# Two graph attention layers on one core: layer two's table made inside layer one's loop

## The chip, the cores and the metric

One core of a Trainium2 chip runs the whole program; the other cores are idle. The metric is device time in microseconds (us), from launch to end, for one call with fixed inputs.

## The reference

A recommender: two graph attention (GAT) layers over 12,500 services with 200,000 random edges and one self-loop for each node, then a dense layer. Cut to what matters here:

```python
h = (x @ W).reshape(N, heads, Fout)
e = leaky_relu(a_s[src] + a_d[dst])
ex = exp(e - segment_max(e, dst)[dst])
alpha = ex / (segment_sum(ex, dst)[dst] + 1e-16)
out = segment_sum(h[src] * alpha, dst) + bias
g = gat_conv(service_emb, src, dst, W1, ..., heads=2)
g = elu(g)
g = gat_conv(g, src, dst, W2, ..., heads=1)
y = concatenate([user_emb[user_idx], g[context_idx]]) @ fc_w + fc_b
```

Layer two is needed only for the nodes that `context_idx` asks for, and those are few.

## The kernel before

**Sort.** The edges and self-loops, 212,500 keys, are sorted by target node. After that a *tile* is 128 successive edges, 64 tiles are a *group* of layer one, and there are 26 groups. A group's edges end at a little over 480 successive nodes.

**Layer one** (`sum_messages`). Five engines run loops of their own, held together by semaphores. For each group POOL issues 64 indirect DMAs (L1103), one for a tile, each of which fetches 128 rows of `table1` (64 inputs, a one, four scores) into one half of `fetched`; there are two halves, so POOL works one group ahead, and starts a group once PE has read the last tile of the group two before it (`summed`). When all 64 have landed, PE turns the scores (L1129), DVE makes the group's weights with scans and small steps (L1196 to L1261), ACT takes the exponentials (L1168, L1169). Then a loop over the 64 tiles: DVE makes the tile's one-hot matrix, weighted (L1288), PE multiplies it with the fetched rows (L1150, 256 columns in float32, which the trace shows as two instructions), DVE adds the 65 x 256 sums to the accumulator `acc` at the tile's first node (L1270). Four PSUM banks (`SLOTS`) let PE run a little behind. Row 64 of `acc` holds each node's sum of weights, for the division.

**Between the layers** (`update_nodes`, a block of its own). After the last group SP brings the 25,600 sums of weights into a tile of 128 rows, DVE inverts them (L1407), and they go back to DRAM. Then, for 25 chunks of 512 nodes: POOL brings the chunk's inverses, spread over 64 partitions for each head (L1367); PE multiplies `acc` with W1 (L1389); DVE divides (L1421) and takes the part below zero (L1426); ACT does Relu and Exp (L1446, L1447); DVE joins the two to the ELU (L1414); PE multiplies with W2 and the two attention vectors (L1382); ACT copies the rows (L1439, L1440); SP stores them to `table2` (L1467). Three slots keep several chunks in flight.

**Layer two.** `index_asked` (a block) unpacks the edges of asked nodes (L714 on); if more than four groups of 32 tiles are asked for, it goes on in a branch. `sum_messages` then runs four groups of 32 tiles, and a second branch for the rest. `finish_nodes` divides, and `dense_layer` multiplies.

What sets the order is the program's text, engine by engine; a block ends with a barrier of all engines.

Of the kernel before, what the change touches and what calls it, by code (L numbers as in the profile page):

```python
# [23 lines left out]
F32 = mybir.dt.float32  # L24
# [47 lines left out]
GRANULE = 4  # L72
ROWS2 = 32
# [53 lines left out]
def weights_and_sort(nc, dram, keep):  # L127


    with ExitStack() as stack:  # L130
# [126 lines left out]
        def _(pool):  # L257
# [15 lines left out]
            mine.then(g.memset(keep["w1z"][:, :, :], 0.0))  # L273
            pool.sem_inc(zeroed, 1)
# [378 lines left out]
def index_asked(nc, dram, keep):  # L653

    with ExitStack() as stack:
        m = Mem(nc, stack, "index2")
        more = m.sbuf("more", [P, SHIFTS * GRANULE], I32)
        code = m.sbuf("code", [P, SHIFTS * GRANULE], I32)  # L660
        codes = m.sbuf("codes", [P, SHIFTS * GRANULE])
        row_bits = m.sbuf("row_bits", [P, P], I32)
        need_bits = m.sbuf("need_bits", [P, P], I32)
        count_bits = m.sbuf("count_bits", [P, P], I32)
        row = m.sbuf("row", [P, P])
        need = m.sbuf("need", [P, P])
        until = m.sbuf("until", [P, P])
        place = m.sbuf("place", [P, P])
        loop = m.sbuf("loop", [P, P])
        first = m.sbuf("first", [P, 1])  # L670
        marks = m.sbuf("marks", [P, 3, P], BF16)
        turned = m.psum("turned", [P, 2, P])
        turned_first = m.psum("turned_first", [1, P])

        more_in = m.sem("more_in")
        step = m.sem("step")
        indexed = m.sem("indexed")
        turned_all = m.sem("turned_all")
        copied = m.sem("copied")
        marks_in = m.sem("marks_in")  # L680
        block = stack.enter_context(nc.Block())
        groups_in = P // ROWS2
        own = slice(GRANULE, GRANULE + P)

        def each_batch(eng):
            groups = eng.value_load(keep["asked_groups"][0:1, 0:1], min_val=1, max_val=GROUPS2)
            yield 0
            with only_if(eng, groups_in, groups):
                yield from range(1, BATCHES2)

        @block.sync
        def _(sp):
            flat = dram["granules"].tensor
            for b in each_batch(sp):
                if b:
                    sp.wait_ge(copied, b)
                    sp.dma_start(more[:, :], bass.AP(tensor=flat, offset=b * P * P - GRANULE,
                                                     ap=[[P, P], [1, SHIFTS * GRANULE]])).then_inc(more_in, 16)
                sp.wait_ge(indexed, b + 1)
                for h in range(groups_in):  # L700
                    sp.dma_start(keep["marks2"][:, :, b * groups_in + h, :], marks[h * ROWS2:(h + 1) * ROWS2, :, :]
                                 ).then_inc(marks_in, 16)
                sp.wait_ge(marks_in, 16 * groups_in * (b + 1))

        @block.vector
        def _(dve):
            v = nc.vector
            mine = Steps(dve, step)
            for b in each_batch(dve):
                if b:  # L710
                    dve.wait_ge(more_in, 16 * b)
                    dve.wait_ge(marks_in, 16 * groups_in * b)
                keys = more if b else keep["keys2"]
                mine.did(v.tensor_scalar(code[:, :], keys[:, :], NODE_BITS, FIELD << 1 | 1,  # L714
                                         ALU.logical_shift_right, ALU.bitwise_and))
                mine.did(v.tensor_scalar(row_bits[:, :], keys[:, own], FIELD, None, ALU.bitwise_and))
                mine.settle()
                mine.did(v.tensor_copy(codes[:, :], code[:, :]))
                mine.did(v.tensor_scalar(need_bits[:, :], code[:, own], 1, None, ALU.bitwise_and))
                mine.did(v.tensor_scalar(count_bits[:, :], code[:, own], 1, None, ALU.logical_shift_right))  # L720
                mine.did(v.tensor_copy(row[:, :], row_bits[:, :]))
                mine.settle()
                mine.did(v.tensor_copy(need[:, :], need_bits[:, :]))
                mine.did(v.tensor_copy(until[:, :], count_bits[:, :]))
                mine.did(v.tensor_tensor(marks[:, 0, :], codes[:, own], codes[:, GRANULE - 1:GRANULE + P - 1],
                                         ALU.not_equal))
                mine.did(v.tensor_tensor(marks[:, 1, ::-1], codes[:, own], codes[:, GRANULE + 1:GRANULE + P + 1],
                                         ALU.not_equal))
                mine.settle()
                mine.did(v.tensor_tensor(first[:, :], until[:, 0:1], need[:, 0:1], ALU.subtract))  # L730
                mine.did(v.tensor_tensor(loop[:, :], marks[:, 0, :], need[:, :], ALU.mult))
                mine.settle()
                mine.did(v.scalar_tensor_tensor(out=place[:, :], in0=until[:, :], scalar=first[:, 0:1], in1=need[:, :],
                                                op0=ALU.subtract, op1=ALU.mult))
                mine.did(v.tensor_scalar(marks[:, 2, :], loop[:, :], -NEG, NEG, ALU.mult, ALU.add))
                mine.did(v.tensor_scalar(marks[:, 0:2, :], marks[:, 0:2, :], NEG, None, ALU.mult))
                mine.settle()
                mine.then(v.tensor_scalar(place[:, :], place[:, :], -1.0, None, ALU.add))
                dve.sem_inc(indexed, 1)
                dve.wait_ge(turned_all, b + 1)  # L740
                tiles = slice(b * P, (b + 1) * P)
                mine.did(v.tensor_copy(keep["rows"][:, tiles], turned[:, 0, :]))
                mine.did(v.tensor_copy(keep["places"][:, tiles], turned[:, 1, :]))
                mine.then(v.tensor_copy(keep["window"][0:1, tiles], turned_first[:, :]))
                dve.sem_inc(copied, 1)

        @block.tensor
        def _(pe):
            for b in each_batch(pe):
                pe.wait_ge(indexed, b + 1)  # L750
                if b:
                    pe.wait_ge(copied, b)
                nc.tensor.transpose(turned[:, 0, :], row[:, :], keep["ident"][:, :])
                nc.tensor.transpose(turned[:, 1, :], place[:, :], keep["ident"][:, :])
                nc.tensor.transpose(turned_first[:, :], first[:, :], keep["ident"][:, :]).then_inc(turned_all, 1)
# [10 lines left out]
def choose_granules(nc, dram, keep, m, scratch, ps_free, marked, clear):  # L766
# [20 lines left out]
    granule = m.sbuf("granule", [P, per])  # L787
    granules_until = m.sbuf("granules_until", [P, per])
    centred = m.sbuf("centred", [P, per], BF16)
    spare = m.sbuf("spare", [P, 2, per], BF16)  # L790
# [11 lines left out]
    ps_choose = m.psum("ps_choose", [P, 512])  # L802
# [44 lines left out]
    def tensor(pe):  # L847
# [7 lines left out]
        nc.tensor.matmul(ps_totals[:, 1:2], keep["ones"][:, :], granules_until[:, per - 1:per], start=True, stop=True  # L855
# [23 lines left out]
    def vector(dve):  # L879
# [18 lines left out]
        mine.did(v.memset(line[:, 2, :], 0.0))  # L898
        dve.wait_ge(turned, 1)
# [17 lines left out]
        mine.did(v.tensor_reduce(granule[:, :], need.rearrange("p (g e) -> p g e", e=GRANULE), AX.X, ALU.max))  # L917
        mine.settle()
        mine.did(v.tensor_scalar(packed, code, NODE_BITS, None, ALU.logical_shift_left))
        mine.then(v.tensor_scalar(granule[:, :], granule[:, :], few[:, 0:1], None, ALU.subtract))  # L920
        mine.did(v.tensor_tensor(packed, packed, row, ALU.bitwise_or))
        mine.did(v.tensor_tensor_scan(granules_until[:, :], granule[:, :], granule[:, :], 0.0, ALU.add, ALU.max))
# [3 lines left out]
        mine.did(v.tensor_scalar(centred[:, :], granules_until[:, :], -float(centre), None, ALU.add))  # L926
# [83 lines left out]
def each_group(eng, per, most, always, count, body, apart=False):  # L1010

    def run(first, end):
        if apart and end == most:
            with eng.Fori(first // per, end // per - 1) as i:
                body(i)
            body(end // per - 1, last=True)
        else:
            with eng.Fori(first // per, end // per) as i:  # L1020
                body(i)

    run(0, always)
    if always < most:
        groups = eng.value_load(count, min_val=1, max_val=most)
        with only_if(eng, always, groups):
            run(always, most)


def sum_messages(nc, table, keep, marks, acc, heads, stage, rows, groups_most, always, count=None, meanwhile=None):  # L1030

    with ExitStack() as stack:
        m = Mem(nc, stack, stage)
# [57 lines left out]
        def _(pool):  # L1094
# [14 lines left out]
            if meanwhile:  # L1109
                meanwhile["fetch"](pool)  # L1110
# [740 lines left out]
```

## Time and profile before

| | |
|---|---|
| runs, us | 3583.16 median (3580.51 to 3583.24) |
| profiled execution, us | 3583.83 |
| its span, first to last instruction, us | 3582.1 |
| mean granted clock of TensorE | 0.758 |
| busy: PE, DVE, POOL, ACT, us | 2048.6, 2461.9, 1908.1, 158.7 |

The profile is of one execution. Its page has the busy time of each engine and groups of instructions by line; the trace behind it answers for a stretch, a line or an engine. PE is TensorE, DVE VectorE, ACT ScalarE, POOL GpSimd, SP the engine that only issues DMAs here. Busy time alone doesn't tell what bounds a stage: an engine may be busy for three quarters of it and still be waited for at no point. "Idle before" names what ended an engine's idle time; "issue" is time in which it waited for nothing that the profile shows.

### The profile page before, as it was taken

Reading aid. Unit: us, or ns where it says so; the run is one execution under the profiler, and the core shown is the slowest. Engines: PE = TensorE matmul, PEld = TensorE weight load, DVE = VectorE, ACT = ScalarE, POOL = GpSimd, SP = SyncE. Lnnn points to the kernel's source line nnn. Section 1 sums busy time; section 2 is a strip of 40 time slices with the busy share of each in tenths; the row PEclk is TensorE's granted clock in tenths of the full one; section 3 lists DMA queues with packets and bytes.
Section 4 is the critical chain, followed back from the end, with each engine's and each line's share of the span. In section 5 each row is a group of like instructions: output and inputs, shape, how many; then the busy total and the mean of one; then the engine's idle time right before and its main releaser. Section 6 shows DMA issues by size and latency. Waiting matters only on the chain. (4 is left out here: it accounts for less than half of the span.)

```text
span 3582.1 us, 34385 instructions
## 1 busy us (share of the span) xinstructions
PE 2048.6 (57%) x7324; PEld 1078.4 (30%) x7325; DVE 2461.9 (69%) x5963; ACT 158.7 (4%) x436; POOL 1908.1 (53%) x2007
## 2 busy tenths in 40 slices
PE   1221115655555555655555656555589234999999
PEld 1211101211112222211122222111135113888887
DVE  9999987776667777766767777766663345555554
ACT  0000002000000000000000000000003000100000
POOL 1410067777777777777777777777731572400000
PEclk6555556787777888777778787877775566999999
DMA  2100021111111111111111111111112114855544
GB/s 91 40 0 0 0 72 28 29 29 29 29 29 29 29 29 29 29 29 29 29 29 29 29 29 29 29 29 29 24 42 67 28 27 126 205 229 231 235 193 187
DMA packets 110722, 217.87 MB, mean 61 GB/s; under 512 B 61810, under 2 KB 65202, under 8 KB 97998
## 3 DMA queue, kind: packets, MB, share of 16 engines
q0 software_dynamic: 64416, 72.05, 11.1%
q1 hardware_dynamic: 44312, 127.39, 9.3%
q10 hardware_dynamic: 1808, 16.64, 1.2%
q14 instruction: 154, 1.26, 0.1%
q8 instruction: 32, 0.52, 0.1%
HBM read 101.20 MB, written 113.26 MB: 60 GB/s over the span
## 5 line engine op out<-in xcount | busy, mean ns | idle before, releaser
L1103 POOL DMA_INDIRECT layer_fetched<-table,layer_rows_now x1792 | 1723.4, 962 | 595.5 <-issue 541.4
L1150 PE MATMUL layer_ps_sum<-layer_onehot,layer_fetched 128*65 128x256 f32 (+1 forms) x3584 | 1168.2, 424 | 262.2 <-DVE layer_onehot L1288 158.0
L1288 DVE SCALAR_TENSOR_TENSOR layer_onehot<-layer_ps_weights,layer_places_now,layer_weights_now 128x256 f32<-128x256 f32 (+1 forms) x1792 | 823.9, 463 | 44.3 <-issue 43.3
L1270 DVE TENSOR_TENSOR graph_acc<-graph_acc,layer_ps_sum 65x256 f32 (+1 forms) x1792 | 711.5, 397 | 33.0 <-PE layer_ps_sum L1150 14.8
L1150 PEld LDWEIGHTS layer_ps_sum<-layer_onehot,layer_fetched 128*65 128x65 f32 x3584 | 401.6, 147 | 1018.6 <-DVE layer_onehot L1288 982.1
L1677 DVE TENSOR_TENSOR dense_results<-dense_ps,dense_fc_b 128x500 f32<-128x500 f32 x400 | 271.3, 678 | 251.4 <-PE dense_ps L1732 251.4
L1732 PE MATMUL dense_ps<-dense_w_high,dense_x_low 128*128 128x500 f32 x800 | 312.2, 390 | 0.1
L1732 PE MATMUL dense_ps<-dense_w_high,dense_x_high 128*128 128x500 f32 x800 | 311.5, 389 | 0.0
L1732 PE MATMUL dense_ps<-dense_w_low,dense_x_high 128*128 128x500 f32 x800 | 311.4, 389 | 0.0
L1129 PE MATMUL layer_ps_scores<-all_ident,layer_fetched 128*64 128x128 f32 (+1 forms) x112 | 29.5, 413 | 481.1 <-DMA layer_fetched<-table,layer_rows_now 481.1
L1200 DVE TENSOR_TENSOR layer_own_loop<-layer_ps_scores,graph_marks 64x256 f32<-64x256 f32 (+1 forms) x30 | 11.9, 398 | 384.3 <-PE layer_ps_scores L1129 384.3
L1129 PEld LDWEIGHTS layer_ps_scores<-all_ident,layer_fetched 128*64 128x64 f32 (+1 forms) x112 | 14.8, 158 | 495.1 <-issue 493.3
L1732 PEld LDWEIGHTS dense_ps<-dense_w_low,dense_x_high 128*128 128x128 f32 x800 | 150.8, 189 | 30.8
L1732 PEld LDWEIGHTS dense_ps<-dense_w_high,dense_x_low 128*128 128x128 f32 x800 | 150.6, 188 | 31.1 <-DVE dense_x_low L1664 0.5
L1732 PEld LDWEIGHTS dense_ps<-dense_w_high,dense_x_high 128*128 128x128 f32 x800 | 150.8, 188 | 30.4
L383 PE MATMUL sort_turned<-all_ident,sort_key_a 128*128 128x128 f32 x112 | 25.4, 420 | 221.9 <-DVE sort_key_a L525 221.9
L835 POOL IOTA layer_wanted<- 128x34 f32 x1 | 0.2, 178 | 269.8 <-POOLq L130 269.8
L286 POOL DMA_INDIRECT all_ranks<-rank_of,sort_idx x48 | 54.3, 1132 | 126.8 <-DMA rank_of<-sort_rank 112.5
L1143 PE MATMUL layer_ps_weights<-all_ident,layer_weight 64*128 64x64 f32 (+1 forms) x56 | 12.7, 321 | 160.3 <-ACT layer_weight L1169 160.3
L1168 ACT ACTIVATE layer_factor<-layer_old 1x2 f32<-1x2 f32 (+1 forms) x30 | 6.1, 203 | 2150.0 <-DVEq L1262 2150.0
L1389 PE MATMUL update_ps_sums<-graph_acc,all_w1z 65*128 (+1 forms) x100 | 91.6, 1072 | 8.4 <-DVE update_mean L1421 7.3
L383 PEld LDWEIGHTS sort_turned<-all_ident,sort_key_a 128*128 128x128 f32 x112 | 22.9, 226 | 224.1 <-DVE sort_key_a L525 224.1
(295 smaller groups left out, 1682.1 us busy)
## 6 DMA issues: line engine op xcount, KB each, us to landing
out<-dense_results SPq DMA_DIRECT2D x80, 1250.0 KB, 4.4
layer_fetched<-table,layer_rows_now POOLq DMA_INDIRECT x1792, 2.4
dense_raw<-in_L_rec_fc_w ACTq DMA_DIRECT2D x4, 2500.0 KB, 12.4
update_inverse<-inverses POOLq DMA_DIRECT2D x50, 128.0 KB, 2.8
dense_fc_b<-in_L_rec_fc_b ACTq DMA_DIRECT2D x5, 1250.0 KB, 13.0
table<-sort_table SPq DMA_DIRECT2D x1, 3369.1 KB
table<-update_rows SPq DMA_DIRECT2D x25, 134.0 KB, 2.7
sort_nodes<-in_L_rec_service_emb SPq DMA_DIRECT2D x1, 3125.0 KB
```

The source lines that it names most:

```text
L286: nc.gpsimd.indirect_dma_start(keep["ranks"][:, c:c + 1], None, dram["rank_of"], bass.IndirectOffsetOnAxis(ap=idx[:, c:c + 1], axis=0)).th ...
L383: last = nc.tensor.transpose(out, inp, ident[:, :])
L1103: nc.gpsimd.indirect_dma_start(fetched[:, r, :], None, table, bass.IndirectOffsetOnAxis(ap=rows_now[:, r:r + 1], axis=0)).then_inc(landed[ ...
L1129: t = nc.tensor.transpose(ps_scores[:, c, :], fetched[:, tiles, LOADS + c], ident[:, :])
L1143: nc.tensor.transpose(turned_weights[:, h, :], weight[:, h, :], ident[0:rows, 0:rows])
L1150: nc.tensor.matmul(ps_sum[r % SLOTS][0:LOADS, 0:heads * P], fetched[:, half * rows + r, 0:LOADS], onehot[:, r % SLOTS].rearrange("p h c -> ...
L1200: mine.did(v.tensor_tensor(own_loop[:, :, :], ps_scores[:, heads:both, :], marks[:, 2, bass.ds(group, 1), :].to_broadcast([rows, heads, P] ...
L1270: v.tensor_tensor(to, to, ps_sum[q % SLOTS][0:LOADS, 0:heads * P].rearrange("p (h c) -> p h c", h=heads), ALU.add).then_inc(added, 1)
L1288: v.scalar_tensor_tensor(out=onehot[:, r % SLOTS, :, :], in0=lane_close.unsqueeze(1).to_broadcast([P, heads, P]), scalar=places_now[:, r:r ...
L1389: t = nc.tensor.matmul(ps_sums[slot_of[j]][:, :], keep["w1z"][:, h, :], acc[:, h, bass.ds(i * size, size)], start=(h == 0), stop=(h == HEA ...
L1677: v.tensor_tensor(results[:, t % ring, piece(s)], ps[s][:, 0:cols], fc_b[:, slot, piece(s)], ALU.add).then_inc(biased, 1)
L1732: q = nc.tensor.matmul(ps[s][:, 0:cols], a[:, k, own], b[:, slot, k, piece(s)], start=(n == 0), stop=(n == len(terms) - 1))
```

## The change

`update_nodes` is gone. `node_updates` has its steps as small functions, and layer one's loop calls them: from group 3 on, each group also makes the 512 rows of the chunk three groups behind it, so 23 of the 25 chunks lie inside the loop, and the last two (the second of them two blocks of 128 nodes) follow it as a tail. The sums of weights are no longer brought from DRAM: a new constant `den_of`, which has ones in row 64, lets PE spread them over 64 partitions for each head; DVE then adds EPS and takes the reciprocal of all 128 x 512. A chunk's columns are given to PE by four registers, loaded from `chunk_at`. If a chunk weren't complete when its group comes (its last node not below the group's first), `chunk_at` points elsewhere and a flag sends layer two to its general path, which makes the whole table again; that path now has one branch, after the four groups that always run. `index_asked` becomes functions: its first batch is a block without a branch.

The core of the diff:

```diff
+def node_updates(nc, dram, keep, m, acc):
...
+    def weighted(bank, weights, at, b):
+        for h in range(HEADS1):
+            t = nc.tensor.matmul(bank[:, b * P:(b + 1) * P], keep[weights][:, h, :],
+                                 acc[:, h, bass.ds(at, P)], start=(h == 0), stop=(h == HEADS1 - 1))
...
+    def den(pe, n, at, b, slot=0, blocks=CHUNK):
+        if b == 0 and slot == 0:
+            pe.wait_ge(rows_copied, n + 1)
+        t = weighted(rooms[slot][0], "den_of", at, b)
...
+    def sums(pe, n, at, b, slot=0, blocks=CHUNK):
+        if b == 0:
+            pe.wait_ge(inverted, n + 1)
+        t = weighted(rooms[slot][0], "w1z", at, b)
...
+    def invert(dve, n, slot=0, blocks=CHUNK):
+        bank, nodes, _ = rooms[slot]
+        dve.wait_ge(den_ready, n + 1)
+        nc.vector.tensor_scalar(nodes[:, 0, 0:blocks * P], bank[:, 0:blocks * P], EPS, None, ALU.add
+                                ).then_inc(eps_added, 1)
+        dve.wait_ge(eps_added, n + 1)
+        nc.vector.reciprocal(nodes[:, 0, 0:blocks * P], nodes[:, 0, 0:blocks * P]).then_inc(inverted, 1)
...
+    def loop_tensor(pe, r, c, at):
+        if r == 2:
+            _, at[:] = nc.values_load_multi_w_load_instructions(
+                keep["chunk_at"][0:1, bass.ds(c * CHUNK, CHUNK)], engines=[mybir.EngineType.PE], min_val=0,
+                max_val=WIDTH - P, skip_runtime_bounds_check_because="made within the accumulator's width")
+        for step, rows in ((den, (4, 6, 8, 10)), (sums, (18, 20, 22, 24))):
+            if r in rows:
+                b = rows.index(r)
+                step(pe, c, at[b], b)
+        if 40 <= r < 40 + CHUNK:
+            rows_of(pe, c, r - 40)
+
+    def loop_vector(dve, r, c):
+        for step, at in ((invert, 14), (divide, 28), (below, 30), (elu, 36)):
+            if r == at:
+                step(dve, c)
+
+    def loop_scalar(act, c):
+        parts(act, c)
+        copy_rows(act, c)
+
+    def loop_sync(sp):
+        with sp.Fori(0, EARLY) as c:
+            store(sp, c, c)
...
+    def tail_vector(dve):
+        for n, slot, blocks in both:
+            invert(dve, n, slot, blocks)
+        set_ones(dve, 1)
+        for n, slot, blocks in both:
+            divide(dve, n, slot, blocks)
+            below(dve, n, slot, blocks)
+        for n, slot, blocks in both:
+            elu(dve, n, slot, blocks)
...
+            runs = [(0, 1, (False, False)), (1, 2, (False, True)), (2, pairs - 1, (True, True)),
+                    (pairs - 1, pairs, (True, True), True)]
+            group_runs = [(0, LAG, False), (LAG, always, True)]
...
+                        if chunks[half]:
+                            update["loop"]["tensor"](pe, r, group - LAG, at)
...
+            if update:
+                pe.wait_ge(added, always * rows + SLOTS)
+                update["tail"]["tensor"](pe)
...
+                    if chunks[half]:
+                        update["loop"]["scalar"](act, group - LAG)
...
                     if r >= 2:
                         add_run(r - 2)
+                    if chunk:
+                        update["loop"]["vector"](dve, r, group - LAG)
...
-def update_nodes(nc, dram, keep, acc):
```

`rows_of` (PE), `divide`, `below` and `elu` (DVE), `parts` and `copy_rows` (ACT) and `store` (SP) hold the instructions of before's L1382, L1421, L1426, L1414, L1446 and L1447, L1439 and L1440, and L1467, now with one slot. In `choose_granules` DVE gets eight small instructions that make `chunk_at` and the flag, and PE one; POOL gets three memsets for `den_of` in the sort.

Where the instructions go: in DVE's tile loop of layer one, before, one tile (one-hot, waits, add) is

```order
L1288 SCALAR_TENSOR_TENSOR layer_onehot<-layer_ps_weights,layer_places_now,layer_weights_now 128x256
L1266 REGISTER_ALU
L1268 REGISTER_ALU [waits layer1_summed]
L1270 ISA [waits layer1_added]
L1270 TENSOR_TENSOR graph_acc<-graph_acc,layer_ps_sum 65x2x128
```

and now, at tile 14 of a group, from group 3 on,

```order
L1586 SCALAR_TENSOR_TENSOR layer_onehot<-layer_ps_weights,layer_places_now,layer_weights_now 128x256
L1564 REGISTER_ALU
L1566 REGISTER_ALU [waits layer1_summed]
L1568 ISA [waits layer1_added]
L1568 TENSOR_TENSOR graph_acc<-graph_acc,layer_ps_sum 65x2x128
L1105 REGISTER_ALU
L1106 TENSOR_SCALAR graph_nodes_now<-graph_ps_node 128x512 [waits update_den_ready]
L1109 RECIPROCAL graph_nodes_now<-graph_nodes_now 128x512 [waits update_eps_added]
L1586 SCALAR_TENSOR_TENSOR layer_onehot<-layer_ps_weights,layer_places_now,layer_weights_now 128x256
```

The two instructions of `invert` stand between two tiles, and DVE makes no one-hot while they run; divide, below and ELU stand likewise behind tiles 28, 30 and 36.

On PE, in the same loop, the register load stands behind tile 2, and the first block's sums of weights behind tile 4 (in the rows, `graph_ps_node` is the one PSUM bank of a chunk, and `graph_acc` the accumulator):

```order
L1225 TENSOR_LOAD graph_chunk_at
L1420 REGISTER_ALU
L1422 MATMUL layer_ps_sum<-layer_onehot,layer_fetched 65x256 [waits layer1_added,layer1_onehot_ready]
L1420 REGISTER_ALU
L1422 MATMUL layer_ps_sum<-layer_onehot,layer_fetched 65x256 [waits layer1_added,layer1_onehot_ready]
L1079 REGISTER_ALU
L1073 ISA [waits update_rows_copied]
L1073 MATMUL graph_ps_node<-graph_acc,all_den_of 128x128
L1073 ISA
L1073 MATMUL graph_ps_node<-graph_acc,all_den_of 128x128
```

Before, nothing stood there but a tile's register step and matmul. Each of the eight blocks of this kind adds two matmuls of 128 columns.

At layer one's end DVE had, before, a branch to a new block (L1035) and 25 chunks. Now the tail follows the loop in the same block, with its second chunk in `layer_fetched` and a bank of `layer_ps_sum`, and behind it comes layer two's index (L708):

```order
L1040 COMPARE_AND_BRANCH
L1106 TENSOR_SCALAR graph_nodes_now<-graph_ps_node 128x512 [waits update_den_ready]
L1109 RECIPROCAL graph_nodes_now<-graph_nodes_now 128x512 [waits update_eps_added]
L1106 TENSOR_SCALAR layer_fetched<-layer_ps_sum 128x256 [waits update_den_ready]
L1109 RECIPROCAL layer_fetched<-layer_fetched 128x256 [waits update_eps_added]
L1101 MEMSET layer_fetched 128x268
L1115 TENSOR_TENSOR graph_nodes_now<-graph_ps_node,graph_nodes_now 128x512 [waits update_sums_ready,update_inverted]
L1121 TENSOR_SCALAR graph_nodes_now<-graph_nodes_now,all_b 128x512 [waits update_divided]
L1115 TENSOR_TENSOR layer_fetched<-layer_ps_sum,layer_fetched 128x256 [waits update_sums_ready,update_inverted]
L1121 TENSOR_SCALAR layer_fetched<-layer_fetched,all_b 128x256 [waits update_divided]
L1128 SCALAR_TENSOR_TENSOR graph_nodes_now<-graph_nodes_now 128x512 [waits update_parts_ready]
L1128 SCALAR_TENSOR_TENSOR layer_fetched<-layer_fetched 128x256 [waits update_parts_ready]
```

Each step of the tail does both chunks before the next step begins, so that one chunk's step runs while the other's result is waited for.

## Rows read from the trace of the kernel before

**Rows 1.** Stretches: us, busy (count) per engine, granted clock, DMA share
```profile
581.00:2582.00 2001.00, 1133.05 (x3550) 398.69 (x3550) 1413.22 (x4100) 26.23 (x124) 1512.91 (x1602) 0.79 0.15 29
2648.00:2788.00 140.00, 127.58 (x300) 75.76 (x300) 44.17 (x78) 39.44 (x100) 25.96 (x50) 0.50 0.27 73
```

**Rows 2.** Waits, 700 to 2500 us: engine line waited for, us, times, longest
```profile
PE layer_ps_scores L1129 <- DMA layer_fetched<-table,layer_rows_now: 330.4, 22, 15.4
POOL layer_fetched L1103 <- PE layer_ps_sum L1150: 3.7, 12, 0.3
```

**Rows 3.** Timeline at a group's end: start, us, engine, line, instruction, idle before
```profile
1523.97 2.09 PE L1150 MATMUL layer_ps_sum<-layer_onehot,layer_fetched 128*65 128x256 f32 x6
...
1538.39 0.94 POOL L1103 DMA_INDIRECT layer_fetched<-table,layer_rows_now  x1 [0.30 <-issue]
1539.64 0.95 POOL L1103 DMA_INDIRECT layer_fetched<-table,layer_rows_now  x1 [0.30 <-issue]
1541.04 1.04 PE L1129 MATMUL layer_ps_scores<-all_ident,layer_fetched 128*64 128x128 f32 x4 [14.97 <-DMA layer_fetched<-table,layer_rows_now]
```

**Rows 4.** The page, part 6, the gathers' issue: count and us to landing
```profile
layer_fetched<-table,layer_rows_now POOLq DMA_INDIRECT x1792, 2.4
```

**Rows 5.** Timeline between layer one's last add and layer two's index
```profile
2646.11 1.50 DVE L1270 TENSOR_TENSOR graph_acc<-graph_acc,layer_ps_sum 65x256 f32 x3
...
2783.65 0.17 ACT L1440 COPY update_rows<-update_ps_rows 128x8 f32<-128x8 f32 x1
...
2788.16 0.23 DVE L714 TENSOR_SCALAR index_code<-graph_keys 128x136 int32<-128x136 int32 x1 [6.85 <-PEq L1330]
```

**Rows 6.** Groups by form: line, instruction, shapes, count, busy us, mean ns
```profile
L1446 ACT ACTIVATE update_above<-update_mean,all_b 128x512 f32<-128x512 f32 x25 | 18.0, 721 | 147.3 <-DVE update_below L1426 147.3
L1421 DVE TENSOR_TENSOR update_mean<-update_ps_sums,update_inverse 128x512 f32<-128x512 f32 x25 | 17.3, 692 | 82.2 <-PE update_ps_sums L1389 76.4 <-DMA update_inverse<-inverses 5.8
L1414 DVE SCALAR_TENSOR_TENSOR update_g<-update_below,update_above 128x512 f32<-128x512 f32 x25 | 17.1, 682 | 1.7 <-ACT update_below L1447 1.7
L1426 DVE TENSOR_SCALAR update_below<-update_mean,all_b 128x512 f32<-128x512 f32 x25 | 12.0, 480 | 0.0
L1524 DVE RECIPROCAL finish_weights<-finish_weights 128x4 f32<-128x4 f32 x13 | 2.2, 170 | 0.0
L1407 DVE RECIPROCAL update_spread<-update_spread 128x200 f32<-128x200 f32 x1 | 1.4, 1403 | 0.0
```

**Rows 7.** Timeline of PE in update_nodes, granted clock 0.50
```profile
2669.87 1.81 PE L1382 MATMUL update_ps_rows<-all_w2ext,update_g 128*128 128x67 f32 x8
2671.47 3.72 PE L1389 MATMUL update_ps_sums<-graph_acc,all_w1z 65*128 65x512 f32 x4
```

**Rows 8.** Stretches inside one group of layer one
```profile
1562.00:1579.00 17.00, 15.07 (x48) 4.44 (x46) 16.90 (x48) 0.00 (x0) 12.90 (x14) 1.00 0.15 30
1584.50:1590.00 5.50, 5.30 (x15) 2.24 (x14) 5.42 (x16) 0.00 (x0) 4.17 (x5) 0.71 0.13 26
```

**Rows 9.** Timeline of DVE at tiles 32, 36 and 37 of a group
```profile
1502.17 0.48 DVE L1288 SCALAR_TENSOR_TENSOR layer_onehot<-layer_ps_weights,layer_places_now,layer_weights_now 128x256 f32<-128x256 f32 x1 [1.66 <-issue]
...
1505.24 0.47 DVE L1288 SCALAR_TENSOR_TENSOR layer_onehot<-layer_ps_weights,layer_places_now,layer_weights_now 128x256 f32<-128x256 f32 x1
...
1506.10 0.47 DVE L1288 SCALAR_TENSOR_TENSOR layer_onehot<-layer_ps_weights,layer_places_now,layer_weights_now 128x256 f32<-128x256 f32 x1
```

**Rows 10.** Timeline, DVE beside gathers, before layer one's loop
```profile
500.26 4.42 DVE L894 TENSOR_TENSOR_SCAN graph_acc<-graph_acc 128x2048 f32<-128x2048 f32 x1
...
500.54 4.90 POOL L1103 DMA_INDIRECT layer_fetched<-table,layer_rows_now  x1 [0.31 <-issue]
...
520.92 2.28 DVE L917 TENSOR_REDUCE layer_granule<-graph_acc 128x512 f32<-128x2048 f32 x1
522.12 0.95 POOL L1103 DMA_INDIRECT layer_fetched<-table,layer_rows_now  x1 [0.30 <-issue]
```

**Rows 11.** Groups on POOL while DVE makes a group's weights, 1542 to 1556 us
```profile
L1103 POOL DMA_INDIRECT layer_fetched<-table,layer_rows_now x12 | 11.3, 945 | 3.7 <-issue 3.7
```

More of the change, by code:

```diff
@@ L650, in index_tiles @@
     return {"sync": sync, "sync_marks": sync_marks, "tensor": tensor, "scalar": scalar, "vector": vector, "marked": marked}
[L653 to L689, printed above, removed]
@@ L691, in _, with index_asked_first @@
+def index_asked_first(nc, index):
+    with nc.Block() as block:
         @block.sync
         def _(sp):
[L693 to L703, printed above, removed]
+            index["sync"](sp, 0)
@@ L705, in _ @@
         @block.vector
         def _(dve):
[L707 to L745, printed above, removed]
@@ L747, in _ @@
+            index["vector"](dve, 0)
         @block.tensor
         def _(pe):
[L749 to L755, printed above, removed]
+            index["tensor"](pe, 0)
@@ L801, in choose_granules @@
     all_ids = m.sbuf("all_ids", [P, SHIFTS])
[L802 removed]
+    ps_choose = keep["ps_node"]
     ps_offset, ps_limit, ps_totals = ps_choose[:, 0:1], ps_choose[:, 1:2], ps_choose[:, 2:4]
@@ L1007, in only_if @@
         eng.nop()
[L1010 to L1018, printed above, removed]
-        else:
[L1020 to L1027, printed above, removed]
@@ L1035, in sum_messages @@
+def sum_messages(nc, table, keep, marks, acc, heads, stage, rows, always, meanwhile=None, update=None, general=None):
     with ExitStack() as stack:
@@ L1096, in _, with two_groups @@
                 meanwhile["gpsimd"](pool)
-            def two_groups(i):
+            def two_groups(i, chunks, last=False):
                 for half in range(2):
@@ L1162, in _, with two_groups @@
                 nc.scalar.copy(rows_now[:, :], keep["rows"][:, 0:2 * rows]).then_inc(rows_copied, 2)
-            def two_groups(i, last=False):
+            if update:
+                update["first"](act, "scalar")
+            def two_groups(i, chunks, last=False, skipped=0):
                 for half in range(2):
@@ L1191, in _, with one_group @@
             dve.wait_ge(added, SLOTS)
+            if update:
+                update["first"](dve, "vector")
             steps = 24 + 6 * heads
-            def one_group(group):
+            def one_group(group, chunk, marks=marks, skipped=0):
                 mine = Steps(dve, step, group * steps)
-                starts, ends = (marks[:, x, bass.ds(group, 1), :].rearrange("r o e -> r (o e)") for x in range(2))
+                at_marks = bass.ds(group - skipped, 1)
+                starts, ends = (marks[:, x, at_marks, :].rearrange("r o e -> r (o e)") for x in range(2))
                 mine.did(v.tensor_tensor_scan(first[:, :], starts, starts, 0.0, ALU.min, ALU.min))
@@ new lines, in _ @@
+            each_run(dve, group_runs, one_group)
+            if update:
+                update["tail"]["vector"](dve)
+            if general:
+                dve.wait_ge(added, always * rows + SLOTS)
+                for _ in in_general(dve, "vector"):
+                    v.tensor_copy(general["marks"][:, :, 0:always, :], marks).then_inc(cleared, 1)
+                    v.memset(carry[:, :], NEG).then_inc(cleared, 1)
+                    v.memset(carry_back[:, :], NEG).then_inc(cleared, 1)
+                    v.memset(acc, 0.0).then_inc(cleared, 1)
+                    dve.wait_ge(cleared, 4)
+                    join(dve, 3)
+                    each_run(dve, more_group_runs,
+                             lambda group, chunk: one_group(group, chunk, general["marks"], always))
```

542 lines of the change are left out of this document (345 added, 197 removed).

## The prediction

> **What bounds the kernel now.** I read the busy time by stretches first. Layer one's loop takes 2001 us, 56% of the span, and no engine looks full there: DVE is busy for 1413 us, PE for 1133, POOL for 1513 [rows 1]. So the waits come next. In the 22 groups from 700 to 2500 us PE waits 330.4 us for gathered rows, 15.0 us a group, while POOL waits 3.7 us in all for PE [rows 2]. POOL's next gather starts 1.25 us after the last, with only "issue" before it [rows 3]; 64 of them are 80.0 us, and 26 groups of 80.0 us are the whole loop. POOL's issuing of gathers bounds layer one, and PE, DVE and ACT have time to spare in each group.
>
> How much? PE ends a group's last tile at 1523.97 + 2.09 = 1526.06 [rows 3]. The next group's scores are turned at 1541.04, when all its rows have landed; a gather lands 2.4 us after its issue [rows 4], so its last gather is that of 1538.39, and that of 1539.64 is the first of the group after. That one may start only when PE has read the group that ended at 1526.06. The spare time is therefore 1539.64 - 1526.06 = 13.6 us, and not the 15.0 us of PE's wait. Below 13.6 us of added work a group costs nothing.
>
> Behind the loop nothing hides anything: the last add ends at 2647.6, and the index of layer two starts at 2788.16 [rows 5]. That stage of 140.6 us is what the change takes apart. In it PE is busy 128 of 140 us at a granted clock of 0.50, its 1.2 GHz level [rows 1].
>
> **What goes.** All 140.6 us: the reciprocals' way through DRAM, 25 chunks, a barrier.
>
> **What 23 chunks cost inside the loop.** Added DVE work, at 128 x 512: EPS from PSUM, at most 0.69 (the price of the division, which reads PSUM too); division 0.69; below zero 0.48; ELU 0.68 [rows 6]. The reciprocal's price has two rows: 170 ns for 4 columns and 1403 ns for 200 [rows 6], so 6.29 ns a column, and 512 columns take 0.17 + 508 x 0.00629 = 3.37 us, as an estimate. Sum 5.9 us. DVE fills the tile loop (16.90 of 17.00 us, 24 tiles, so 0.71 us a tile [rows 8]), and all of it is added to the group.
>
> Added PE work: 16 matmuls of 128 columns, two instructions each. In update_nodes one instruction of 512 columns takes 3.72/4 = 0.93 us at 0.50 [rows 7]; so 128 columns take 0.23 us there and half of it at full clock. 32 of them are 7.4 us low or 3.7 high; the multiplication with W2 is 8 instructions, 1.81 us low [rows 7] or 0.9 high. At full clock a tile's own two instructions (256 columns) take 0.47 of its 0.71 us, so 64 tiles leave 15 us for 4.6: hidden. At the low clock they do not fit, and a part will run there. In the trace DVE stops 1.66 us at tile 32 for a load of 32 registers, the granted clock of the next stretch is 0.71, and two tiles are 1506.10 - 1505.24 = 0.86 us apart [rows 8, 9]. The reciprocal stops PE for longer, right ahead of the multiplications with W1, and the first sums of weights come while a group's clock is still low. I take four of the eight blocks of both kinds as low and unhidden, 4 x 0.93 = 3.7 us, half a microsecond of W2, and 0.9 us for PE's load of four registers (between nothing and DVE's 1.66 us for 32).
>
> Together 5.9 + 3.7 + 0.5 + 0.9 = 11.0 us a group. Bounds: 7 if PE hides almost all, 16.8 if nothing of its low-clock work hides (5.9 + 7.4 + 1.8 + 1.7). At 11.0 it stays below 13.6: 22 of the 23 groups cost nothing. The last group has no gather behind it: its 11.0 us are paid.
>
> ACT's four instructions (two of about 0.72 [rows 6]) and SP's store hide: ACT waits through most of a group, and SP had nothing in layer one's loop. The weights of the next group need ACT only some 15 us after the landing, long after tile 43, the last that a chunk waits for. The eight small instructions in choose_granules and the memsets lie ahead of the first group, while the first 64 gathers are still being issued; I cost them at nothing.
>
> **The tail** has two chunks, step by step: 16 instructions of sums of weights at the clock of a busy PE, 1.9; EPS and reciprocal 4.1 (the second chunk's 2.2 lie beside PE); 24 of W1 at the low clock, 5.6; division and below of the half-sized chunk 0.7; Relu and Exp of 256 columns 0.9; ELU 0.4; W2 0.9; copies 0.4; some ten handovers between engines, 1. Sum 15.9, say 16 us, between 13 (PE at full clock) and 20. From the last copy to the index it was 2788.16 - 2783.82 = 4.3 us [rows 5]; of that the store's landing and the barrier stay, and a register load goes, so 4.0. Tail 20.0 us.
>
> **Gathers beside DVE.** POOL is the bound, so any microsecond taken from it in the loop is paid 23 times. Rows show that it can be taken: beside a scan of 4.42 us, with both inputs in SBUF, a gather took 4.90 us in place of 0.95; beside a reduction of 2.28 us, with one input, it took 0.95 [rows 10]. ELU has two SBUF inputs, below zero and the reciprocal one. But while DVE makes a group's weights, with some twenty scans and additions of 0.3 to 0.4 us, 12 gathers still have a mean of 945 ns and 0.31 between them [rows 11]. ELU (0.68) is nearest to those, and the reciprocal in form to the reduction. I take nothing; the upper end is 0.48 + 0.68 = 1.16 us a group, 27 us. The Trainium skill, in SBUF — State Buffer, section Who interferes with whom, speaks against the change here: a DVE instruction with two SBUF inputs contends with a GpSimd one that reads SBUF, and tensor_scalar in a two-port mode locks GpSimd out for its whole length. By that rule each ELU and each below may hold a gather, 3501 us in place of 3474; the scan's row agrees with it, the short steps of rows 11 show no such hold. It also exempts an instruction with one input outside those modes, as the reduction's row does.
>
> **Sum**, against the profiled execution (3583.8, which is its span and 1.7 around it): 3583.8 - 140.6 + 11.0 + 20.0 = 3474.2. The median of the runs is 0.7 below the profiled one, so about 3474 us.
>
> **Rivals.**
>
> *Gathers held.* ELU and below take POOL's time: up to 27 us, 3490 to 3501. For it the scan's row, against it rows 11. Should the reciprocal hold gathers too, another 3.37 x 23 = 78 us, about 3578.
>
> *The spare time overflows.* If a chunk costs x above 13.6 us, 22 groups pay x - 13.6 and the last pays x. At 15 that is 3474 + 31 + 4 = 3509, at the bound of 16.8 it is 3550. For it: the reciprocal's pause and PE's 0.93 us blocks; against it: half the matmuls come at tiles where the clock has risen.
>
> *Slower.* One mechanism: the reciprocal's pause lowers PE's granted clock, and the chunk's interruptions keep it there for the rest of the group. Then the tiles take 0.86 in place of 0.71, 64 x 0.15 = 9.6 us, on top of the 16.8: 26 us, 12.8 over, 22 x 12.8 + 15 = 297 more, 3771. It decides from x = 18.4 on, where 22 x (x - 13.6) + (x - 11) eats the gain of 109.6. Against it: after the pause at tile 32 the clock is back at 1.00 within a few tiles.
>
> *The change doesn't do what it says.* If one chunk counts as late, layer two makes the table again and takes all 52 groups of 32 gathers at 40 us: over 2000 us more. A group ends at about 12,500/26 = 481 nodes, so group 25 begins near node 12,020, and chunk 22 ends at 11,776; the margin of some 250 nodes is thousands of random edges.
>
> **How the numbers follow.** Forecast 73% (3460 to 3490: the last group 7 to 13.6 us and the tail 17 to 24 give 3467 to 3481, and I leave about 7 us, a measurement's uncertainty, on either side); gathers held 10% (3490 to 3501, the reciprocal a tenth of it); overflow 12% (most of it up to 3509, a third beyond); slower 3%; late 1%; other 1%. The range 3460 to 3512 leaves out the far part of the overflow and the last three. No change within 0.2% (7 us, about what a measurement of this kernel can tell from no change) takes a sum between the cases: 1%. Faster 95%, same 1%, slower 4%.
>
> **What would show it.** Right: scores turned every 80.0 us as before; PE's wait for gathers down from 15.0 to about 4 us a group; last add to index about 20 us; reciprocal near 3.4 us; gathers at 0.94. Wrong: POOL waiting for PE by microseconds in each group, gathers over 1.25 us apart near tiles 30 and 36, or tiles of 0.86 us through half a group.

## The result, and the profile after

The changed kernel takes 3478.0 us (median of 4 runs, 3477.1 to 3480.9) against 3583.2 (3580.5 to 3583.9): 0.9709 of the time before, interval 0.9692 to 0.9726, so 105 us faster. The forecast of 3474 is 4 us below it, and the time lies inside its range. That it is so close is luck: two of its terms were wrong, by 9.1 and 4.7 us in opposite directions, and hid each other. The rows below show it; the experiments say why.

The stretches of the changed kernel from the first scores to layer one's last add, and from there to layer two's index (columns as in [rows 1]: the length, then busy time and count of PE, of its weight loads, of DVE, ACT and POOL, the granted clock, the DMA share and GB/s):

```profile
581.50:2663.30 2081.80, 1249.55 (x4612) 592.48 (x4612) 1601.72 (x4377) 65.81 (x220) 1551.85 (x1633) 0.78 0.18 29
2663.30:2683.60 20.30, 11.26 (x60) 10.58 (x60) 9.50 (x12) 2.83 (x8) 0.00 (x0) 0.61 0.06 14
```

The second stretch is what is left of the 140 us stage of [rows 1]. The marks that the sum needs stand in the timeline: first and last scores, last add, last copy, index. In [rows 5] are the old ones for the end.

```profile
581.57 1.04 PE L1401 MATMUL layer_ps_scores<-all_ident,layer_fetched 128*64 128x128 f32 x4 [16.05 <-DMA layer_fetched<-table,layer_rows_now]
...
2591.43 1.04 PE L1401 MATMUL layer_ps_scores<-all_ident,layer_fetched 128*64 128x128 f32 x4 [10.74 <-DMA layer_fetched<-table,layer_rows_now]
...
2661.76 1.50 DVE L1568 TENSOR_TENSOR graph_acc<-graph_acc,layer_ps_sum 65x256 f32 x3
...
2679.72 0.17 ACT L1145 COPY layer_fetched<-layer_ps_sum 128x4 f32<-128x4 f32 x1
...
2683.53 0.23 DVE L708 TENSOR_SCALAR graph_marks<-graph_keys 128x136 int32<-128x136 int32 x1 [6.27 <-PEq L1259]
```

The first and last scores of the kernel before:

```profile
581.30 1.04 PE L1129 MATMUL layer_ps_scores<-all_ident,layer_fetched 128*64 128x128 f32 x4 [15.57 <-DMA layer_fetched<-table,layer_rows_now]
...
2582.05 1.04 PE L1129 MATMUL layer_ps_scores<-all_ident,layer_fetched 128*64 128x128 f32 x4 [17.03 <-DMA layer_fetched<-table,layer_rows_now]
```

From first to last scores it is 2591.43 - 581.57 = 2009.9 us; before, it was 2582.05 - 581.30 = 2000.7. The last group lasts 2663.26 - 2591.43 = 71.8 us from its scores to the end of its last add; before it was 2647.61 - 2582.05 = 65.6. So the 106.1 us between the two spans are made up thus:

| part | forecast | measured |
|---|---|---|
| the old stage goes | -140.6 | -140.6 |
| tail, last add to index | +20.0 | +20.3 |
| last group's own chunk | +11.0 | +6.3 |
| loop, first to last scores | 0 | +9.1 |
| ahead of the loop, and from the index to the end | 0 | -1.2 |

The waits of the changed kernel from 700 to 2500 us answer to [rows 2]:

```profile
PE layer_ps_scores L1401 <- DMA layer_fetched<-table,layer_rows_now: 208.6, 22, 14.8
POOL layer_fetched L1364 <- issue: 437.0, 1434, 0.3
```

PE still waits 9.5 us a group for gathers, where 4 were forecast, and POOL waits for nothing but its own issue: the spare time did not overflow. POOL remains the bound, but its gathers have become longer. The groups by form in the same stretch (columns as in [rows 6]) give the price of each added instruction:

```profile
L1364 POOL DMA_INDIRECT layer_fetched<-table,layer_rows_now x1434 | 1363.8, 951 | 437.0 <-issue 437.0
L1109 DVE RECIPROCAL graph_nodes_now<-graph_nodes_now 128x512 f32<-128x512 f32 x21 | 70.4, 3353 | 0.7
L1106 DVE TENSOR_SCALAR graph_nodes_now<-graph_ps_node 128x512 f32<-128x512 f32 x21 | 14.3, 683 | 0.0
L1115 DVE TENSOR_TENSOR graph_nodes_now<-graph_ps_node,graph_nodes_now 128x512 f32<-128x512 f32 x21 | 14.3, 681 | 0.0
L1128 DVE SCALAR_TENSOR_TENSOR graph_nodes_now<-graph_nodes_now 128x512 f32<-128x512 f32 x21 | 14.3, 681 | 0.0
L1121 DVE TENSOR_SCALAR graph_nodes_now<-graph_nodes_now,all_b 128x512 f32<-128x512 f32 x21 | 10.4, 496 | 0.0
```

**Where the gathers lose time.** From the 64th gather to the last of the loop I took every step from one start to the next and looked for DVE's instruction beside those over 1.29 us. Before, there are 7 such steps, 1.44 the longest. Now there are 43: 14 lie beside ELU (L1128) with 4.8 us in excess of 1.25, 14 beside below zero (L1121) with 4.4, the other 15 are short ones (1.3 us in all), and none lies beside the reciprocal. One group of the changed kernel, the timelines of POOL and DVE put together:

```profile
1104.87 0.94 POOL L1364 DMA_INDIRECT layer_fetched<-table,layer_rows_now  x1 [0.30 <-issue]
1106.12 1.14 POOL L1364 DMA_INDIRECT layer_fetched<-table,layer_rows_now  x1 [0.30 <-issue]
...
1106.64 0.49 DVE L1121 TENSOR_SCALAR graph_nodes_now<-graph_nodes_now,all_b 128x512 f32<-128x512 f32 x1
...
1109.12 0.48 DVE L1586 SCALAR_TENSOR_TENSOR layer_onehot<-layer_ps_weights,layer_places_now,layer_weights_now 128x256 f32<-128x256 f32 x1 [1.26 <-issue]
...
1112.55 1.68 POOL L1364 DMA_INDIRECT layer_fetched<-table,layer_rows_now  x1 [0.30 <-issue]
1112.74 0.68 DVE L1128 SCALAR_TENSOR_TENSOR graph_nodes_now<-graph_nodes_now 128x512 f32<-128x512 f32 x1
1114.54 0.94 POOL L1364 DMA_INDIRECT layer_fetched<-table,layer_rows_now  x1 [0.30 <-issue]
```

The two gathers that meet L1121 and L1128 take 1.14 and 1.68 in place of 0.94. The second DVE row is tile 32: DVE's stop for its load, 1.66 us in [rows 9], is now 1.26, so below zero sits in time that DVE had lost anyway.

**Where the chunk's time goes.** Stretches of one group: the reciprocal's pause, the seven tiles behind it, the next six, and the second half:

```profile
1571.50:1576.20 4.70, 1.05 (x4) 0.19 (x2) 4.67 (x6) 0.00 (x0) 3.48 (x5) 0.93 0.15 30
1576.20:1582.50 6.30, 5.90 (x17) 3.75 (x18) 5.28 (x15) 0.00 (x0) 4.78 (x6) 0.51 0.18 28
1582.50:1587.00 4.50, 4.42 (x26) 2.98 (x25) 4.49 (x14) 0.00 (x0) 3.59 (x4) 1.00 0.19 33
1592.20:1615.70 23.50, 20.65 (x69) 8.47 (x70) 23.33 (x64) 0.44 (x2) 17.71 (x20) 0.93 0.20 33
```

PE is idle for most of the pause, the granted clock behind it is 0.51, its 1.2 GHz level (0.50 to 0.70 over these tiles in the 23 groups), and DVE is no longer full (5.28 of 6.30 us: it waits for PE's tiles by 1.0 us). Then the clock is back at 1.00. Over groups 3 to 25, tile by tile against the kernel before, the added time is 4.0 us at the pause, 0.4 at the division, 0.0 at below zero and the stop behind it, 0.5 at ELU: 4.9 us of DVE. Division and ELU take 0.68 each, but lengthen the group by less. PE's part is 0.3 at the sums of weights, 0.8 between tiles 18 and 28, 0.2 late in the group.

### The profile page after: what moved, and what is told of

The parts are those of the page before. It is cut to its first block and busy times, and to the rows that moved or that the text cites. A ratio compares the mean times of both kernels' runs of the same rounds, so it can differ in the third digit from the quotient of the medians.

```text
span 3476.0 us, 35242 instructions
## 1 busy us (share of the span) xinstructions
PE 2002.0 (58%) x8007; PEld 1189.8 (34%) x8008; DVE 2561.7 (74%) x6020; ACT 160.3 (5%) x434; POOL 1893.0 (54%) x1960
## 3 DMA queue, kind: packets, MB, share of 16 engines
q14 instruction: 155, 1.26, 0.1%
## 5 line engine op out<-in xcount | busy, mean ns | idle before, releaser
L1422 PEld LDWEIGHTS layer_ps_sum<-layer_onehot,layer_fetched 128*65 128x65 f32 x3584 | 436.9, 153 | 955.8 <-DVE layer_onehot L1586 904.7
L1109 DVE RECIPROCAL graph_nodes_now<-graph_nodes_now 128x512 f32<-128x512 f32 x24 | 80.5, 3353 | 0.8
```

Of the source, the lines that this page charges most:

```text
L1109: nc.vector.reciprocal(nodes[:, 0, 0:blocks * P], nodes[:, 0, 0:blocks * P]).then_inc(inverted, 1)
L1422: nc.tensor.matmul(ps_sum[r % SLOTS][0:LOADS, 0:heads * P], fetched[:, half * rows + r, 0:LOADS], onehot[:, r % SLOTS].rearrange("p h c -> ...
```

## The experiments

The theory after this reading (A): ELU and below zero take the 9 us in the loop, and the last group pays DVE's pause and little of PE's work. All variants below compute what the changed kernel computes. The lines of the diffs are shortened.

**Both pieces through PSUM.** `bank` is the chunk's PSUM bank, free between the division and the multiplication with W2.

```diff
-tensor_tensor(nodes[:, 0], bank, nodes[:, 0], ALU.mult)
+tensor_tensor(bank, bank, nodes[:, 0], ALU.mult)
-tensor_scalar(nodes[:, 1], nodes[:, 0], b1, 0.0, ALU.add, ALU.min)
+tensor_scalar(nodes[:, 1], bank, b1, 0.0, ALU.add, ALU.min)
-activation(nodes[:, 2], nodes[:, 0], ACT.Relu, bias=b1)
+activation(bank, bank, ACT.Relu, bias=b1)
-scalar_tensor_tensor(out=nodes[:, 2], in0=nodes[:, 1], scalar=-1.0, in1=nodes[:, 2], ...)
+scalar_tensor_tensor(out=nodes[:, 2], in0=nodes[:, 1], scalar=-1.0, in1=bank, ...)
```

> The division writes into the chunk's PSUM bank, below zero reads it there, ReLU works in place in that bank, and ELU takes its second input from it, so neither below zero nor ELU reads or writes SBUF alone any more. Theory A (below zero and ELU hold POOL's gathers, about 9 us in the whole loop): no gather beside them starts over 1.3 us after the one before, scores are turned 80.0 us apart, and the time falls by 8 to 9 us to about 3469; below zero itself takes 0.69 us instead of 0.48, 0.2 us more in the last group. Theory B (the gathers are stretched by something else in the added work: the reciprocal, the store, a longer loop body): the same 43 stretched gathers, scores still 80.3 us apart, 3478 us.

Measured: 3471.7 us (3471.5 to 3473.1, 4 runs), 0.9686 of the time before (0.9670 to 0.9702). Its groups, 700 to 2500 us:

```profile
L1364 POOL DMA_INDIRECT layer_fetched<-table,layer_rows_now x1442 | 1361.7, 944 | 439.4 <-issue 436.9 <-PE layer_ps_sum L1422 2.4
L1121 DVE TENSOR_SCALAR graph_nodes_now<-graph_ps_node,all_b 128x512 f32<-128x512 f32 x21 | 15.5, 738 | 0.0
```

The mean gather is back at 944 ns, none beside the two pieces takes more than 0.96 us, and the scores run from first to last in 2000.7 us, as before the change: all of the 9.1 us was theirs. The total falls by 6.4 and not by 9, since in this run the last group is 1.2 us longer (73.0), the tail 0.5, and the first scores come 2.2 us later, while 0.9 are gained behind the index. The intervals of the two ratios, this one's and the changed kernel's, overlap, so it is the loop's span and not the total that carries this reading. Reading PSUM costs below zero 0.24 us, where 0.2 was expected.

**One piece at a time.** The lines of the diff above for below zero alone (first three changes, ReLU writing to SBUF), then for ELU alone (ReLU from SBUF into the bank, and ELU's input).

> The division writes into the PSUM bank and below zero and ReLU read it there; ELU still has two inputs in SBUF. Theory A: the stretched gathers at below zero are gone, those at ELU stay; the loop's excess falls from 9 to about 4.8 us, 3473 us. If only instructions with two SBUF inputs hold gathers, below zero held none of its own and the excess stays near 9.

> ReLU writes into the PSUM bank, and ELU takes its second input from there; below zero still goes from SBUF to SBUF. Theory A: the stretched gathers at ELU are gone, those at below zero stay; the loop's excess falls from 9 to about 4.4 us, 3474 us. If only two-port copies like below zero hold gathers, ELU's stay and the excess stays near 9.

Measured, one run each: 3481.3 us with ELU left in SBUF, 3475.8 with below zero left. Their gathers' means, in this order:

```profile
L1364 POOL DMA_INDIRECT layer_fetched<-table,layer_rows_now x1434 | 1363.6, 951 | 436.9 <-issue 436.3 <-PE layer_ps_sum L1422 0.6
```

```profile
L1364 POOL DMA_INDIRECT layer_fetched<-table,layer_rows_now x1438 | 1363.4, 948 | 438.3 <-issue 438.3
```

As A said, each piece that stays in SBUF holds gathers and the other one holds none; that it would keep its share is wrong. From first to last scores it is 2010.7 and 2006.3 us. ELU alone stretches 17 steps by 10.1 us, below zero alone 22 by 6.3, against 4.8 and 4.4 together. The first total is thus the one expected if below zero held nothing; the second run, with its 22 held beside below zero, rules that out. What a hold costs depends on where it meets the gather. The longest one of ELU, and one of below zero, in the same order:

```profile
951.73 1.90 POOL L1364 DMA_INDIRECT layer_fetched<-table,layer_rows_now  x1 [0.30 <-issue]
...
952.14 0.68 DVE L1128 SCALAR_TENSOR_TENSOR graph_nodes_now<-graph_nodes_now 128x512 f32<-128x512 f32 x1
```

```profile
1668.40 1.47 POOL L1364 DMA_INDIRECT layer_fetched<-table,layer_rows_now  x1 [0.30 <-issue]
...
1668.57 0.48 DVE L1121 TENSOR_SCALAR graph_nodes_now<-graph_nodes_now,all_b 128x512 f32<-128x512 f32 x1
```

An ELU that begins 0.41 us into a gather makes it 0.96 longer, more than the ELU takes; one that begins 0.45 us ahead of it adds 0.10. One rule fits them: the 17 gathers held here by ELU, and the 14 of the changed kernel, end 0.81 or 0.82 us after the ELU ends, whenever it began (951.73 + 1.90 = 953.63, and 952.14 + 0.68 = 952.82). A gather that has run for 0.42 us or more when ELU begins takes its 0.94 or 0.95. So a held gather goes on only when the ELU has ended, and then still needs most of its time. The forecast's upper end of 0.48 + 0.68 a group was no strict bound, then. The Trainium skill, in SBUF — State Buffer, section Who interferes with whom, names both kinds, the instruction with two SBUF inputs and tensor_scalar in a two-port mode, and exempts what has one SBUF input outside those modes; the runs agree on all three, with none held at the reciprocal of 3.35 us. That below zero runs in such a mode no run shows by itself. That the lock lasts for the whole instruction fits the held gathers: 21 of the 22 that below zero alone holds end 0.81 to 0.83 us after it. What the lock costs the gather is another number, from nothing up to 0.96 us.

**PE's blocks done twice.**

```diff
-        for h in range(HEADS1):
+        for h in list(range(HEADS1)) * times:
...
-                step(pe, c, at[b], b)
+                step(pe, c, at[b], b, times=2)
```

> Each of the eight blocks of matmuls of a chunk in the loop (sums of weights and the multiplication with W1) is done twice, with the same result; 32 more instructions a chunk. Theory A (PE's work of a chunk is nearly all hidden behind DVE's pace in the tile loop, so the forecast's 3.7 us for low-clock blocks was too much): the last group grows by under 1 us, the tail not at all, 3478 to 3479 us. Rival, the forecast's term: half the blocks run unhidden at the low clock, the last group grows by about 3.7 us, 3482 us; the other groups hide it in their spare time in both cases.

Measured: 3480.6 us (one run). The groups with a chunk grow from 72.1 to 75.2 us on average, the last one to 75.7. A's "under 1 us" is wrong. The total rises by only 2.6, although the first scores come 1.8 us later: from first to last scores it is 2006.5 us, since the pieces meet the gathers elsewhere and the excess over 2000.7 falls from 9.1 to 5.7. Of the 3.0 us, 1.4 lie at the sums of weights and 1.7 behind the pause, and in both places every second tile is now 0.31 us longer. The room in DVE's pace is finite: about one block in two tiles fits, a second does not. The forecast's mechanism (blocks that do not fit are paid) is right, but its 3.7 us for four unhidden blocks is about what twice the work brings (0.3 + 0.8 + 3.0), not the work itself.

**More reciprocals: how much is left to spare?** With 2, then 4, repeated into a scratch slice ahead of the real one:

```diff
+        if slot == 0 and not isinstance(n, int):
+            for k in range(2):
+                nc.vector.reciprocal(nodes[:, 1, 0:blocks * P], nodes[:, 0, 0:blocks * P]).then_inc(repeated, 1)
+                dve.wait_ge(repeated, 2 * n + k + 1)
```

> Each chunk in the loop computes its reciprocal two more times into a scratch slice (the tail does not): 6.6 us more DVE work a group. Theory A (a group had 13.6 us to spare before the change, the chunk takes about 6 of it, some 7 to 8 are left): only the last group pays, so 3478 + 6.6 = 3485 us, scores still 80.3 to 80.4 us apart, POOL waits for PE not at all. Rival (little is left to spare, or the longer pause keeps PE at its low clock so that the tiles after it take 0.86 us): every group pays several microseconds, over 3500 us.

> Each chunk in the loop computes its reciprocal four more times: 13.2 us more DVE work a group. Theory A: that is 5 to 6 us over what is left to spare, so 22 groups pay 5 to 6 us and the last one 13.2: 3478 + 110 to 132 + 13 = 3601 to 3623 us, POOL waits 5 to 6 us a group for PE, and the scores are 85 to 86 us apart. Rival (a pause of 16 us keeps PE at 1.2 GHz for much of the group): up to 9.6 us a group on top, some 3800 us. The reciprocal reads and writes SBUF with one input: if it held gathers, those beside it would be over 3 us apart in both runs.

Measured: 3519.8 us with two (3518.8 to 3520.5), 3670.3 with four (one run): 42 and 192 us more, where A gave 7 and 123 to 145. POOL's waits for PE, 700 to 2500 us, with two and with four:

```profile
POOL layer_fetched L1369 <- PE layer_ps_sum L1427: 28.0, 19, 2.3
```

```profile
POOL layer_fetched L1369 <- PE layer_ps_sum L1427: 152.0, 19, 8.7
```

The overflow that the forecast named as a rival is thus made real, at 28.0/19 = 1.5 and 152.0/19 = 8.0 us a group. A failed on both sides of its sum. The work is longer: beside the pause, longer by 6.8 and 13.5 us, the tiles of W1 take 0.8 to 0.9 more, and from the scores' first use to the last add DVE takes 7.5 and 14.2 us more in all. And the spare time is shorter, because another engine runs out of it first. DVE's wait for the scores, 700 to 2500 us, before, in the changed kernel, with two and with four reciprocals more:

```profile
DVE layer_own_loop L1200 <- PE layer_ps_scores L1129: 265.8, 22, 12.5
```

```profile
DVE layer_own_loop L1498 <- PE layer_ps_scores L1401: 147.1, 22, 14.2
```

```profile
DVE layer_own_loop L1503 <- PE layer_ps_scores L1406: 25.9, 2, 13.8
```

```profile
DVE layer_own_loop L1503 <- PE layer_ps_scores L1406: 25.6, 2, 14.1
```

The first two groups of this stretch come behind groups without a chunk; in the other 20 DVE waits 6.1 us on average in the changed kernel, and in these two runs not at all. So DVE itself sets the pace there, and POOL's waits follow from it: 7.5 and 14.2 less 6.1 leave 1.4 and 8.1 us, and the scores are 81.8 and 88.4 us apart where they were 80.4. With the 1.5 and 8.0 us 22 times, and with 7.3 and 17.7 us more in the last group, the two totals come out to within 3 us. In neither run is a gather beside a reciprocal stretched: the long steps lie at the group's end, at ELU, at below zero and, by some 0.1 us each, where DVE makes the weights. The clock, with four (the pause, the seven tiles behind it, the next six, the second half):

```profile
1644.40:1662.70 18.30, 1.10 (x4) 0.20 (x3) 18.13 (x10) 0.00 (x0) 14.04 (x15) 0.61 0.18 29
1662.70:1669.00 6.30, 5.90 (x16) 3.78 (x17) 5.28 (x15) 0.00 (x0) 4.78 (x6) 0.50 0.17 28
1669.00:1673.80 4.80, 4.65 (x26) 3.05 (x26) 4.64 (x14) 0.00 (x0) 3.58 (x5) 1.00 0.19 31
1679.00:1702.30 23.30, 20.55 (x69) 8.41 (x70) 23.22 (x63) 0.44 (x2) 12.70 (x14) 0.93 0.17 28
```

The granted clock falls within this pause, to a mean of 0.61. Behind it come a stretch at 0.50 no longer than behind one reciprocal and the same 0.93 in the second half: the rival "Slower", a clock that stays low, does not happen even here.

**The inverse on ACT**, on top of both pieces in PSUM, in the loop and in the tail:

```diff
-dve: tensor_scalar(nodes[:, 0], bank, EPS, None, ALU.add); reciprocal(nodes[:, 0], nodes[:, 0])
+act: activation(nodes[:, 0], bank, ACT.Ln, bias=eps); activation(nodes[:, 0], nodes[:, 0], ACT.Exp, scale=-1.0)
```

> On top of both pieces in PSUM, ACT makes the inverse as the exponential of minus the logarithm (with EPS as its bias), in the loop and in the tail; DVE's addition of EPS and its reciprocal go, 4.0 us a chunk. Theory A (the chunk's price in the last group is DVE's pause; PE's work hides in DVE's pace): the last group falls by 3.5 to 4 us, from 73.0 to about 69.2, the tail by 1 to 2.5 us (two passes of ACT for each chunk, some 0.7 and 0.4 us each, in place of 0.67 + 3.29 and half of that), the gathers stay at 1.25, so 3471.7 - 5 to 6.5 = 3465 to 3467 us, and PE's wait for gathers grows by about 4 us a group. Rival (without the pause PE's 16 matmuls a chunk fall on tiles that leave no room, or ACT has to reload its tables of functions between logarithm and exponential at more than a microsecond each): the last group falls by under 2 us and the tail not at all, 3470 us or more.

Measured: 3463.2 us (3463.0 to 3463.7, 4 runs), 0.9663 of the time before (0.9647 to 0.9679), 8.5 below the version without it; 1.9 of these lie ahead of the first scores, where the edit changes next to nothing. PE's wait, ACT's table loads of the loop and, of one group, the seven tiles that lay behind the pause:

```profile
PE layer_ps_scores L1405 <- DMA layer_fetched<-table,layer_rows_now: 300.5, 22, 14.9
```

```profile
L1107 ACT ACT_TABLE_LOAD x21 | 26.9, 1283 | 0.4
L1110 ACT ACT_TABLE_LOAD x21 | 26.9, 1283 | 0.4
```

```profile
1568.50:1573.50 5.00, 4.70 (x22) 2.32 (x21) 5.00 (x15) 0.65 (x2) 3.78 (x5) 1.00 0.19 28
```

The last group falls from 73.0 to 67.4 us, by 5.6 where A gave up to 4: DVE's 4.0, and 1.0 of the multiplications with W1, which cost nothing once the clock stays at 1.00 (as it does around these tiles in all 23 groups) and DVE full. So what PE's blocks cost in the changed kernel comes for the most part from the pause ahead of them. The rival's table loads are there, two of 1.28 us a chunk: in the loop they hide, in the tail one stands in the path of the inverse and eats part of the gain (19.3 us against 20.7). This version beats both kernels.

## Why the prediction was right, and where it was not

- **The bound.** Right: POOL's gathers bound layer one, spare time pays for the chunks, and POOL waits for no one.
- **What goes, and the tail.** Right: 140.6 us, and 20.3 for 20.0.
- **The reciprocal.** The extrapolation over the columns gave 3.37 us; it is 3.353.
- **"DVE sum 5.9, all of it added to the group".** A mis-sized term: 4.9. The prices held, but not all of them was added to the group: below zero (0.5) falls into DVE's stop at tile 32, which the prediction had read but not used, and division and ELU lengthen the group by 0.4 and 0.5 where they take 0.68 each.
- **"Four of the eight blocks as low and unhidden, 3.7, half a microsecond of W2, 0.9 for PE's load".** The largest mistake in the last group: 1.3 us for all of it. The blocks mostly fit into the tiles; W2's eight and the load of four registers add nothing at their tiles. Twice the work costs 3.0 more, and without the pause the 0.8 to 1.0 at W1's blocks is gone.
- **"Gathers beside DVE: I take nothing".** The step that failed in kind. The case "gathers held", 10% in the forecast, is what happens, at a third of its upper end (9.1 of 27 us; only 22 groups have gathers beside their chunk, not 23). The row that decided it, the short steps of [rows 11], was the wrong neighbour: those steps of 0.3 to 0.4 us rarely stretch a gather now either, while 0.48 and 0.68 do. Why they rarely do stays open: they are shorter, but also have 64 partitions or fewer. The scan's row [rows 10] and the Trainium skill's rule pointed the right way. The reciprocal's exemption held.
- **The spare time.** 13.6 us is what POOL had. DVE had less, 265.8/22 = 12.1, and the runs with more reciprocals show that DVE's runs out first and that DVE then sets the pace. It changed nothing, since a chunk takes 6.3, but it would have in the case at 13. (By its own formula the rival "Slower" decides from 18.3 us on, not 18.4.)
- **The sum.** -4.7 and +9.1 leave 4.4 us, with 0.3 of the tail and less 1.2 ahead of the loop and behind the index: 3478 and not 3474.

## What to carry to other kernels

When POOL's issue of gathers is the bound, as here, added DVE work is judged by its operands and not only by its time: pieces with two SBUF inputs and SBUF-to-SBUF tensor_scalars were paid, while the same work through a free PSUM bank, and a long reciprocal, cost the gathers nothing. A long instruction on the engine that paces PE was paid twice, 4.0 us for itself and 1.0 in the low clock behind it, so it belongs on an engine that waits. The time that a loop has to spare is that of the engine with the least of it: 12.1 us on DVE here, with 13.6 on POOL and 15.0 on PE. And a total that fits is no proof of its terms: compare each term with the trace before building on the sum.

## What the runs showed that was not expected

A hold can exceed the instruction that causes it: 0.96 us at an ELU of 0.68. In the five runs whose ELU has two SBUF inputs and whose gathers it holds, all 73 held gathers end 0.81 or 0.82 us after it. Of two DVE instructions with one SBUF input each, the one of 3.35 us (reciprocal) holds no gather, and the one of 0.48 (tensor_scalar) does. ACT's change between logarithm and exponential costs 1.283 us each time. And the stretch at 1.2 GHz behind DVE's pause does not grow with the pause: in the groups inside the loop it ends 3.1 to 6.3 us after one reciprocal and 3.1 to 6.5 us after five.
